# Softmax division moved ahead of the transposition and onto GpSimd, in a fused chain of attention layers

**Profiler page.** How to read it: one execution, slowest core, us unless ns; L and a number is a source line. 1 busy time by engine, 2 the same in 40 slices (tenths; PEclk the granted TensorE clock), 3 DMA queues, 4 the chain that set the end, 5 groups by cost and what they waited for, 6 DMA issues and landing times.

```text
span 1056.3 us, 16567 instructions
## 1 busy us (share of the span) xinstructions
PE 968.7 (92%) x5840; PEld 722.4 (68%) x5840; DVE 523.5 (50%) x1861; ACT 503.1 (48%) x1310; POOL 37.3 (4%) x56
## 2 busy tenths in 40 slices
PE   4998999998989999899979989999889899898998
PEld 3765886566658776667856658766666687676676
DVE  2198246576554214594122963466755431148920
ACT  2597213664651024793335962157467210449921
POOL 3000100000000001000000010000000000010000
PEclk9999999697999999999989999998979999999999
DMA  7210313000000020000322003310000000200022
GB/s 238 99 54 2 113 35 133 1 2 1 1 1 1 1 80 1 1 1 2 120 65 81 2 1 120 113 48 2 2 1 2 2 1 0 80 1 1 2 75 75
DMA packets 25398, 41.14 MB, mean 39 GB/s; under 512 B 2496, under 2 KB 18960, under 8 KB 25312
## 3 DMA queue, kind: packets, MB, share of 16 engines
q1 hardware_dynamic: 22656, 33.25, 9.3%
q0 software_dynamic: 912, 3.51, 1.0%
q10 hardware_dynamic: 1744, 3.28, 0.9%
HBM read 38.98 MB, written 1.05 MB: 38 GB/s over the span
## 4 chain that ended last, share of the span: by engine, by line
PE 63%; DVE 23%; issue 7%; ACT 5%; ACTq 1%; POOL 1%; DMA 0%; SPq 0%; DVEq 0%; POOLq 0%
PE bank L726 33%; PE bank L742 10%; DVE masked L1161 8%; PE bank L664 6%; DVE probs L1189 5%; PE bank L715 3%; PE bank L635 3%; PE bank L751 3%; ACT probs L994 2%; PE bank L701 2%; DVE qT L1199 1%; DVE h L1206 1%; PE bank L709 1%; PE bank L627 1%; DVE rsum L1180 1%
## 5 line engine op out<-in xcount | busy, mean ns | idle before, releaser
L994 ACT ACTIVATE probs<-masked,negmax 128x256 f32<-128x256 f32 (+1 forms) x384 | 176.4, 483 | 28.6 <-DVE negmax L1161 28.5
L664 PE MATMUL bank<-ident,probs 128*128 128x128 f32 x976 | 166.7, 299 | 20.4 <-DVE probs L1189 14.5
L664 PEld LDWEIGHTS bank<-ident,probs 128*128 128x128 f32 x976 | 109.1, 147 | 74.4 <-issue 54.7
L902 ACT ACTIVATE probsT<-bank 128x512 f32<-128x512 f32 (+1 forms) x228 | 127.8, 566 | 49.2 <-PE bank L664 48.8
L1161 DVE CUSTOM_DVE_ANT_0 masked<-bank,media 128x256 f32<-128x256 f32 x256 | 97.2, 419 | 64.2 <-PE bank L605 64.2
L726 PE MATMUL bank<-hT,w_gu 128*128 128x256 f32 (+1 forms) x384 | 84.7, 381 | 3.5 <-DVE hT L1143 3.5
L1189 DVE TENSOR_SCALAR probs<-probs,rsum 128x256 f32<-128x256 f32 x256 | 80.9, 358 | 4.6
L726 PEld LDWEIGHTS bank<-hT,w_gu 128*128 128x128 f32 (+1 forms) x384 | 68.0, 179 | 19.1 <-DVE hT L1143 4.0
L605 PE MATMUL bank<-kT,qT 64*128 64x256 f32 x512 | 71.5, 399 | 5.2 <-DVE negmax L1161 4.2
L701 PE MATMUL bank<-probsT,v 128*64 128x256 f32 x512 | 65.4, 400 | 3.4 <-ACT probsT L902 3.4
L1167 DVE TENSOR_REDUCE negmax<-bank 128x2 f32<-128x512 f32 x68 | 45.8, 688 | 45.6 <-PE bank L635 38.1
(11 more groups left out here) (149 smaller groups left out, 1371.2 us busy)
## 6 DMA issues: line engine op xcount, KB each, us to landing
w<-L_W SPq DMA_DIRECT2D x8, 1024.0 KB, 6.5
w_kv<-L_Wkv SPq DMA_DIRECT2D x8, 512.0 KB, 4.7
w_q<-L_Wq SPq DMA_DIRECT2D x4, 1024.0 KB, 7.5
w_o<-L_Wo SPq DMA_DIRECT2D x4, 1024.0 KB, 9.9
w_gu<-L_v_gate SPq DMA_DIRECT2D x2, 688.0 KB, 4.3
w_gu<-L_l_gate SPq DMA_DIRECT2D x2, 688.0 KB, 5.7
w_gu<-L_v_up SPq DMA_DIRECT2D x2, 688.0 KB, 6.9
w_gu<-L_l_up SPq DMA_DIRECT2D x2, 688.0 KB, 8.1
```

The lines of the kernel that those rows point to most:

```text
L664: last = tr(PT[:, at:at + P], probs[:, n % PROBS, t, k * P:(k + 1) * P], ident[:, :])
L902: return nc.scalar.activation(dst, src, ACT.Copy, scale=scale)
L994: last = nc.scalar.activation(probs[:, n % PROBS, t, 0:cols], scores, ACT.Exp, bias=negmax[:, n % SMALL, t:t + 1], scale=sign, **summed)
```

**Timings so far.**

- time, median of 3 (lowest to highest): 1053.43 us (1052.74 to 1056.79)
- the profiled execution, its span: 1056.3 us
- TensorE busy: 968.7 us (92%)
- VectorE busy: 523.5 us (50%)
- ScalarE busy: 503.1 us (48%)
- GpSimd busy: 37.3 us (4%)
- chain that ended last: TensorE 63%, VectorE 23%, issue 7%, ScalarE 5%

**Computes.**

```python
sim = jnp.einsum('bhid,bhjd->bhij', q, k)            # "x": 16 heads of 64, masked
attn = jax.nn.softmax(sim, axis=-1)
out = jnp.einsum('bhij,bhjd->bhid', attn, v)
...
scores = jnp.einsum('bhqd,bhkd->bhqk', q * scale, k) # "self": 16 heads of 16, causal; "cross": 16 of 8
p = jax.nn.softmax(scores.astype(jnp.float32), axis=-1).astype(q.dtype)
return jnp.einsum('bhqk,bhkd->bhqd', p, v)
```

**Patch.** Every attention but the one over the memory now sums its exponentials on ScalarE, inverts the sums on VectorE, and divides on GpSimd, two heads behind the scores; TensorE transposes the divided ones. The products with ones are gone from "self" and "cross", and so is VectorE's division of their products. VectorE makes three of eight transposed copies of "x" and four of eight of the narrow ones (none and two of eight before). There is a sixth buffer of exponentials, its place made by putting the memory's values inside another buffer, and LAG_T goes from 4 to 5 while LAG_O stays 7.

```diff
-PROBS, PTS, SMALL, MASKED = 5, 8, 8, 2
-MOVES, MOVED = 8, (1,4)
-LAG_T, LAG_O = 4, 7
+PROBS, PTS, SMALL, MASKED = 6, 8, 8, 2
+MOVED = {"x": (1, 4, 6), "self": (1, 3, 5, 7), "cross": (1, 3, 5, 7)}
+LAG_D, LAG_T, LAG_O = 2, 5, 7
...
+            if 0 <= i - LAG_D < len(items):
+                step("divide", *items[i - LAG_D])
...
+            vmem.append(place(f"vmem{s}", [P, TT, D], at=big + 22 * KB))
...
+        divided = [what_at[n] in ("x", "self", "cross") for n in range(len(head_at))]
+        summed = [divided[n] or what_at[n] == "mem" for n in range(len(head_at))]
...
             def probs_transposed(phase, s, hd):
...
-                if narrow[n]:
-
-                    pe.wait_ge(exp_ready, n + 1)
+                if divided[n]:
+
+                    pe.wait_ge(probs_ready, divided_no(n))
...
-                                for at, columns in ((0, vc[s][:, k, head_of(phase, hd), :]), (T, ones[:, 2 + b, :])):
-                                    last = mm(O[32 * a:32 * a + 32, at:at + T], columns,
-                                              pt[:, k * T:(k + 1) * T], start=first and at == 0, stop=final and at == T,
-                                              tile_position=(0, 32 * a))
+                                last = mm(O[32 * a:32 * a + 32, 0:T], vc[s][:, k, head_of(phase, hd), :],
+                                          pt[:, k * T:(k + 1) * T], start=first, stop=final, tile_position=(0, 32 * a))
...
-                            summed = {} if narrow[n] else {"accum_out": sums[:, n % SMALL, t:t + 1]}
+                            total = {"accum_out": sums[:, n % SMALL, t:t + 1]} if summed[n] else {}
...
+                    elif kind == "divide" and divided[head_no(phase, s, i)]:
+                        n = head_no(phase, s, i)
+
+                        pool.wait_ge(sums_inverted, inverted_no(n))
+                        for t in range(TT):
+                            cols = (t + 1) * P if PHASES[phase] == "self" else T
+                            p_t = probs[:, n % PROBS, t, 0:cols]
+                            last = nc.gpsimd.tensor_scalar(p_t, p_t, rsum[:, n % SMALL, t:t + 1], None, ALU.mult)
+                        last.then_inc(probs_ready, 1)
...
-                        for t in range(TT):
-                            cols = (t + 1) * P if what == "self" else T
-                            p_t = probs[:, n % PROBS, t, 0:cols]
-                            last = ts(p_t, p_t, rsum[:, n % SMALL, t:t + 1], None, ALU.mult)
-                        last.then_inc(probs_ready, 1)
+                        if n >= SMALL and divided[n - SMALL]:
+
+                            dve.wait_ge(probs_ready, divided_no(n - SMALL))
+                        nc.vector.reciprocal(rsum[:, n % SMALL, :], sums[:, n % SMALL, :]).then_inc(sums_inverted, 1)
...
-                            rsums, divided = h[s][:, 0, :], h[s][:, 1, :]
...
-                            then(nc.vector.reciprocal(rsums, O[:, T:2 * T]))
                             if what == "self":
-                                then(tt(divided, O[:, 0:T], rsums, ALU.mult))
                                 for e in range(2):
-                                    last = tt(hT[s][:, e, i // 2, :], divided, expert[:, s, e, :], ALU.mult)
+                                    last = tt(hT[s][:, e, i // 2, :], O[:, 0:T], expert[:, s, e, :], ALU.mult)
                             else:
-                                last = tt(hT[s][:, 1, 0, :], O[:, 0:T], rsums, ALU.mult)
+                                last = copy(hT[s][:, 1, 0, :], O[:, 0:T])
```

More of the change, by code:

```diff
@@ L200, in schedule @@
     return matrix, vector
-NO_BANK = {"stats", "norm", "rotary", "ksplit", "qsplit", "probs", "fuse", "out_rest", "ff2_rest"}
+NO_BANK = {"stats", "norm", "rotary", "ksplit", "qsplit", "probs", "divide", "fuse", "out_rest", "ff2_rest"}
 def head_of(phase, i):
@@ L302, in fused_layers @@
         half = place("half", [P, TT])
-        ones = place("ones", [P, 6, 32])
         gates = place("gates", [P, 4])
@@ L318, in fused_layers @@
             kmem.append(place(f"kmem{s}", [P, KD, T]))
-            vmem.append(place(f"vmem{s}", [P, TT, D]))
             big = region(24 * KB)
+            vmem.append(place(f"vmem{s}", [P, TT, D], at=big + 22 * KB))
             slot_at.append(big)
@@ L381, in fused_layers @@
         probs_ready = sem("probs_ready")
+        sums_inverted = sem("sums_inverted")
         values_done = sem("values_done")
@@ L399, in fused_layers @@
         per_iteration = [s.num for s in (
-            *filled, *drained, negmax_ready, exp_ready, probs_ready, values_done, h_ready, var_ready,
+            *filled, *drained, negmax_ready, exp_ready, probs_ready, sums_inverted, values_done, h_ready, var_ready,
             rstd_ready, stack_ready, split_ready, silu_ready, acts_ready, mgate_ready, vs_zeroed, vc_zeroed, dve_step,
@@ L423, in fused_layers @@
         setup_step = sem("setup_step")
-        ATTN_DMAS, FF_DMAS, MLP_DMAS, L1_DMAS, LATE_DMAS = 4, 2, 4 + 2 * 2, 6, 5
+        ATTN_DMAS, FF_DMAS, MLP_DMAS, L1_DMAS, LATE_DMAS = 4, 2, 4 + 2 * 2, 6, 4
         GAIN = {0: 0, 6: 4, 4: 8, 10: 12, 1: 16, 5: 18, 2: 20}
@@ L461, in fused_layers, with inverted_no @@
         head_at = by_no()
-        narrow = [PHASES[head_at[n][0]] in ("self", "cross") for n in range(len(head_at))]
-        by_dve = [narrow[n] and n % MOVES in MOVED for n in range(len(head_at))]
+        what_at = [PHASES[head_at[n][0]] for n in range(len(head_at))]
+        by_dve = [n % 8 in MOVED.get(what_at[n], ()) for n in range(len(head_at))]
+        divided = [what_at[n] in ("x", "self", "cross") for n in range(len(head_at))]
+        summed = [divided[n] or what_at[n] == "mem" for n in range(len(head_at))]
         def divided_no(n):
-            return n + 1 - sum(narrow[:n + 1])
+            return sum(divided[:n + 1])
+        def inverted_no(n):
+            return sum(summed[:n + 1])
         def readers_no(n):
@@ L648, in probs_transposed @@
                 wait_free(pe, key)
-                if narrow[n]:
+                if divided[n]:
+                    pe.wait_ge(probs_ready, divided_no(n))
+                else:
                     pe.wait_ge(exp_ready, n + 1)
-                else:
-                    pe.wait_ge(probs_ready, divided_no(n))
                 PT = bank_of(key)
@@ L707, in values @@
                                 q0 = k * P
-                                for at, columns in ((0, vs[s][:, k, head_of(phase, hd), :]), (T, ones[:, b % 2, :])):
-                                    last = mm(O[32 * a:32 * a + 32, at + q0:at + T], columns,
-                                              pt[:, k * T:k * T + T - q0], start=first and at == 0, stop=final and at == T,
-                                              tile_position=(0, 32 * a))
+                                last = mm(O[32 * a:32 * a + 32, q0:T], vs[s][:, k, head_of(phase, hd), :],
+                                          pt[:, k * T:k * T + T - q0], start=first, stop=final,
+                                          tile_position=(0, 32 * a))
                             else:
                                 first, final = b == 0 and k == 0, b == 3 and k == TT - 1
-                                for at, columns in ((0, vc[s][:, k, head_of(phase, hd), :]), (T, ones[:, 2 + b, :])):
-                                    last = mm(O[32 * a:32 * a + 32, at:at + T], columns,
-                                              pt[:, k * T:(k + 1) * T], start=first and at == 0, stop=final and at == T,
-                                              tile_position=(0, 32 * a))
+                                last = mm(O[32 * a:32 * a + 32, 0:T], vc[s][:, k, head_of(phase, hd), :],
+                                          pt[:, k * T:(k + 1) * T], start=first, stop=final, tile_position=(0, 32 * a))
                 last.then_inc(values_done, 1)
@@ L983, in _ @@
                             wait_filled(act, ("probsT", *head_at[n - PROBS]))
-                        if n >= SMALL and not narrow[n] and not narrow[n - SMALL]:
-                            act.wait_ge(probs_ready, divided_no(n - SMALL))
+                        if n >= SMALL and summed[n] and summed[n - SMALL]:
+                            act.wait_ge(sums_inverted, inverted_no(n - SMALL))
                         for t in range(TT):
@@ L992, in _ @@
                                 scores, sign = bank_of(key)[:, t * T:t * T + cols], 1.0
-                            summed = {} if narrow[n] else {"accum_out": sums[:, n % SMALL, t:t + 1]}
+                            total = {"accum_out": sums[:, n % SMALL, t:t + 1]} if summed[n] else {}
                             last = nc.scalar.activation(probs[:, n % PROBS, t, 0:cols], scores, ACT.Exp,
-                                                        bias=negmax[:, n % SMALL, t:t + 1], scale=sign, **summed)
+                                                        bias=negmax[:, n % SMALL, t:t + 1], scale=sign, **total)
```

(25 more changed lines are left out.)

**Predicted.** It took VectorE's chain of waits to bound "x", ScalarE just behind, and VectorE's inversions to delay self; 26 us from "x", 8 each from self and cross, 3 at the ends, less 4, gave about 41: 1012 us, 988 to 1042.

**After the run.** New time over old: 1.084, so slower.

The changed kernel takes 1144.72 us (median; 1140.6 to 1147.58) against 1055.11 us for the kernel before: a ratio of 1.084, interval 1.081 to 1.087. It is slower by 8%; the forecast was 1012 us.

What follows compares the result with a forecast made beforehand.

Steps and rivals of the forecast that it cites:

- GpSimd's price: GpSimd's division of 256 columns in the attentions: 0.5 us, so 1.0 us a head, hidden behind ScalarE.
- The other side of the bet: GpSimd takes 0.95 us per 256 columns: "x" 0.34 us a head slower, cross about 0.4; near 1110 us; slower 0.10.
- Fewer products for TensorE taken as a help in cross: Cross-attention: its products with ones leave TensorE too, and it gains as much as self, 8 us.
- A gain of 26 us in "x": "x" attentions: VectorE and ScalarE relieved, 1.36 us a head with waits, 0.20 us less over 128 heads.
- 8 us each from self and cross: Self: about 2.2 us of VectorE's inverting and multiplying go, 1.14 us a head over 64 heads; cross gains as much.
- the 41 us forecast: Whole kernel: 26 us from "x", 8 each from self and cross, some 3 from end divisions, less 4 through GpSimd.

**Why the prediction was wrong.**

The main cause of the 8% is the price of a division on GpSimd. One of 256 columns takes 922 ns there (355 ns on VectorE, in the run where VectorE makes them), and each head of the attentions with 256 columns needs two. They start 0.90 us apart (17 in 15.30 us), so a head takes 1.80 us (57.6 us of GpSimd's time in a stage of 32 heads), more than the 1.56 us that a head of "x" took before. In the changed kernel with the products with ones put back, dividing 2 columns of each block on GpSimd, at 290 ns, in place of all, and nothing else, brought 1136.1 down to 1040.6 us (the kernel before took 1053.7 us beside them).

- **GpSimd's price, estimated at 0.5 us from a memset of 1024 columns in 951 ns: wrong.** This is the step that turned the sign. The division costs 0.28 us to start and 2.5 ns a column (290, 603 and 922 ns for 2, 128 and 256 columns); the memset's rate of 0.93 ns a column is another operation's. The price did not hide behind ScalarE: the chain in "x" became one unbroken row of GpSimd's divisions. The prediction had also quoted the Trainium skill, GPSIMD Engine Reference, section Engine selection, which calls one-input operations on GpSimd roughly line-rate. The trace does not agree: 922 ns against VectorE's 355 ns for the same 256 columns, and 2.5 ns a column against VectorE's 0.53 (287 and 355 ns for 128 and 256 columns).
- **The other side of the bet, 0.95 us a division and 1110 us: the mechanism was right, the time too low.** Its extra 0.34 us a head in "x" and about 0.4 us in "cross" measured 0.31 us (39.3 us over 128 heads) and 0.36 us (23.2 over 64). Those two terms add up to 69 us, which on 1053 us is 1122 and not 1110; where the other 12 us went, the prediction does not say. What it left out is a loss in the self-attention, measured at 26.6 us.
- **Fewer products for TensorE taken as a help in cross, and the clock left out: wrong in self.** In both kernels the granted clock came down to 0.50, the lower of its two levels, some five us into the self-attention. With the products with ones it was back at full 10 to 17 us later, and the mean of a stage was 0.83 to 0.89; without them it stayed, with a mean of 0.56 to 0.59. TensorE's own work became the limit there, at 1.91 us a head against 1.27 with the products at full clock. With the products put back, unused, the changed kernel went from 1144.7 to 1136.1 us, and the same kernel with VectorE dividing from 1088.5 to 1080.9 us. So the clock is worth about 8 us of the whole as things stand, but in self the two causes overlap, since at full clock GpSimd limits that stage too: the two self stages took 124.5 us in the changed kernel, 116.0 with the products put back alone, 119.6 with the division alone cut to 2 columns, and 98.2 with both, against 97.9 before. Either cause alone keeps most of the loss there. In cross the fewer products did help in the one execution that shows it: with 2 columns divided the two cross stages took 103.0 us without the products and 109.6 with them.
- **A gain of 26 us in "x" once VectorE has less to do: wrong even with a division that costs little.** TensorE, shown busy 14.89 of 15 us, was taken as having slack because its ends are modelled. It had none: with 2 columns divided in place of 256 the chain in "x" is TensorE's alone, at 1.55 us a head. Three engines had stood within a few per cent of each other, and relieving one of them moves the limit by that much. The four x stages did fall from 228.0 to 213.2 us, 15 us in place of 26. Most of that lies at the stages' ends, as the pace a head hardly changed: in the third of them the way from the first scores to the first values became 1.8 us shorter and that from the sixth of eight groups of values to the last 2.0 us, of 5.1 us in all.
- **8 us each from self and cross: not found.** The prediction had the other engines waiting while VectorE inverted for 1.77 us. That stood in the chain, but TensorE was not waiting: it is shown busy 15.00 of 15 us around it, and with its products with ones it needs 1.27 us a head there by itself, the pace it already had. With GpSimd dividing 2 columns only and the products back, self took 98.2 us (97.9 before) and cross 109.6 (108.6).

So of the 41 us forecast 13 us came even with the division's price nearly gone and the products with ones back (1040.6 against 1053.7 us), and the division's price of 95 us stood against it.

**What to carry to other kernels.**

Before moving work to an engine that the trace shows idle, find a row with that very operation on it at that size, or measure one: here a memset's rate of 0.93 ns a column stood for a multiply with a scalar per row that takes 2.5. Where three engines are all busy for over 95% of a window, count the fullest one's work a head as the next limit, modelled ends or not, before counting a gain. And after taking matmuls away, look at the granted clock, stage by stage: TensorE was slower here with less to do.

**What the runs showed of the hardware.**

- GpSimd's multiply by a scalar of each row, in place, float32, 128 partitions: 290 ns for 2 columns, 603 ns for 128, 922 ns for 256. The last stayed between 914 and 932 ns in seven windows of 15 us over x, self and cross.
- In the self-attention the granted clock comes down to 0.50 (1.2 GHz) some five us into the stage, in the kernel before as in the changed one; TensorE was shown busy for 3.6 of these 5 us before and for 2.1 to 2.2 after. When TensorE makes scores, transposes and values only, it stays there for most of the stage, busy 15.00 of 15 us, and the stage means are 0.55 to 0.60; with the products with ones added it comes back to full, and the means are 0.80 to 0.89. This held with GpSimd dividing, with GpSimd almost idle and with VectorE dividing, so neither GpSimd's work nor its waits are what decides. What of the products does it was not tried.
- In the cross-attention the mean clock without the products with ones was 0.67 and 0.67 with GpSimd dividing and 0.72 and 0.76 with VectorE dividing; with them it was 0.84 to 0.91. With 2 columns divided the two iterations of one execution differed: 0.86 and 47.7 us, then 0.72 and 55.3 us.
